# Performer's query walk in pairs of token tiles, with the outputs handed over through ScalarE and GpSimd

**Trace summary.** The page is one execution under the profiler, slowest core; times in us unless marked ns, Lnnn a source line. Parts: engine busy times, 40 slices in busy tenths (PEclk is TensorE's granted clock), DMA queues, the critical chain, the costliest instruction groups (busy, mean ns, idle before and its releaser), DMA issues. The chain is left out here.

```text
span 4427.1 us, 198366 instructions
## 1 busy us (share of the span) xinstructions
PE 4229.7 (96%) x86686; PEld 3276.6 (74%) x86686; DVE 2558.4 (58%) x7442; ACT 2190.1 (49%) x5035; POOL 1672.6 (38%) x2778
## 2 busy tenths in 40 slices
PE   6999999999979999999999999999999999999998
PEld 4666666677657777777777777777777787999998
DVE  5666887766645555665565556556665654432333
ACT  3443443555545555555555556555555553213444
POOL 1102334677653333333333333333333332002555
PEclk8999998999999999999999999999999999999999
DMA  4112110000000000000000000000000001332333
GB/s 112 24 24 55 40 40 7 1 2 1 1 14 4 15 5 16 23 12 8 16 15 6 13 16 16 4 16 16 16 4 16 16 15 35 79 87 60 65 64 56
DMA packets 122697, 114.40 MB, mean 26 GB/s; under 512 B 63974, under 2 KB 110395, under 8 KB 121843
## 3 DMA queue, kind: packets, MB, share of 16 engines
q1 hardware_dynamic: 94447, 66.34, 6.4%
q0 software_dynamic: 16768, 23.59, 3.0%
q10 hardware_dynamic: 10628, 11.80, 1.1%
HBM read 59.76 MB, written 41.48 MB: 23 GB/s over the span
## 5 line engine op out<-in xcount | busy, mean ns | idle before, releaser
L2246 PE MATMUL PS<-th_kT,th_qg 64*64 64x274 f32 (+1 forms) x21120 | 1446.5, 393 | 9.7 <-issue 8.6
L1941 POOL TENSOR_TENSOR th_qg<-th_qT,w_th_th 128x180 f32<-128x180 f32 x1760 | 851.4, 506 | 1364.1 <-PE PS L2246 1354.2
L2137 ACT ACTIVATE th_P<-PS 119x600 f32<-119x600 f32 x880 | 649.7, 738 | 850.6 <-PE PS L2232 850.3
L2246 PEld LDWEIGHTS PS<-th_kT,th_qg 64*64 64x64 f32 (+1 forms) x21120 | 841.1, 132 | 225.3 <-issue 35.2
L2055 DVE TENSOR_REDUCE th_nmx<-PS 125x1 f32<-125x548 f32 x880 | 640.4, 728 | 632.5 <-PE PS L2246 631.5
L2232 PEld LDWEIGHTS PS<-th_mixn,th_P 61*55 61x55 f32 x35200 | 661.7, 125 | 194.8 <-issue 81.2
L2232 PE MATMUL PS<-th_mixn,th_P 61*55 61x60 f32 x35200 | 696.9, 214 | 56.0 <-issue 49.6
L2147 ACT ACTIVATE th_P<-PS,th_nb 125x548 f32<-125x548 f32 x880 | 623.0, 708 | 109.0 <-DVE th_nb L2058 108.8
L1374 POOL TENSOR_SCALAR ga_P<-ga_P,ga_rw 110x110 f32<-110x110 f32 (+4 forms) x240 | 265.4, 1117 | 158.8 <-DVE ga_rw L1542 158.0
L2058 DVE TENSOR_SCALAR th_nb<-th_nmx,w_th_b 125x1 f32<-125x1 f32 x880 | 240.2, 273 | 32.2
L2271 PE MATMUL PS<-th_P,th_v 119*32 119x90 f32 (+1 forms) x11520 | 253.5, 244 | 4.3 <-issue 3.1
(11 more groups left out here) (366 smaller groups left out, 6412.7 us busy)
## 6 DMA issues: line engine op xcount, KB each, us to landing
pf_xT<-pf_spill SPq DMA_DIRECT2D x32, 412.5 KB, 5.4
ex_tokens<-th_xn SPq DMA_DIRECT2D x124, 82.5 KB
pf_spill<-pf_xT SPq DMA_DIRECT2D x16, 412.5 KB, 3.8
ex_turned<-th_rT SPq DMA_DIRECT2D x16, 412.5 KB, 3.1
ex_x<-ex_turned SPq DMA_DIRECT2D x32, 206.2 KB, 4.0
out_h<-X SPq DMA_DIRECT2D x16, 330.0 KB
ex_w<-in_L_ffn_W ACTq DMA_DIRECT2D x18, 288.0 KB
ex_w<-in_L_ffn_W ACTq DMA_DIRECT2D x8, 576.0 KB
```

What stands on the lines that cost most here:

```text
L1941: ins = pool.tensor_tensor(qg[:, m % SB, :, 64 * s:64 * s + HQ].rearrange("p c (h n) -> p c h n", n=QH), qT[:, im % 2, :, at + s * QH:at + ...
L2137: act.activation(P2[:, :, :, at * QT:(at + 1) * QT].rearrange("p t h (s n) -> p s (t h) n", s=2), PS[0:PK, MB:MB + 2, 0:VO].rearrange("p s ...
L2246: ins = pe.matmul(PS[o:w, bank + a, 0:HK], qg[s, p, c, o:w], kT[s, im % 2, c, :], start=c == 0, stop=c == NC - 1)
```

**Old kernel.**

- time, median of 3 runs: 4424.52 us (4421.49 to 4429.08)
- the profiled execution: its time, its span: 4428.94 us, 4427.1 us
- query walk: first and last start of the 80 head maxima (line 863): 376.1 us, 719.3 us
- 640 to 700 us, in the query walk: PE busy: 57.48 us
- the same: VectorE (DVE) busy: 53.35 us
- the same: ScalarE (ACT) busy: 24.41 us
- the same: GpSimd (POOL) busy: 21.85 us
- the same: granted TensorE clock, as a share of full speed: 1.00

**Reference program.**

```python
# per head; m = 44 random features
q1 = ratio * (exp(q @ proj.T - diag(q) - max(q @ proj.T)) + 1e-4)
k1 = ratio * (exp(k @ proj.T - diag(k) - max(all)) + 1e-4)
kv, ksum = einsum('bhnm,bhnd->bhmd', k1, v), sum(k1, axis=n)
z = 1.0 / einsum('bhnm,bhm->bhn', q1, ksum)
out = einsum('bhnm,bhmd->bhnd', q1, kv) * z[..., None]
h = h + out.reshape(B, N, C) @ W_proj + b_proj
```

**Change tried.** The walk after the features goes by pairs of tiles. A pair's numerators (two blocks of 110 columns) and denominators (two more) fill one PSUM bank, `NB`; the last 64 channels of both tiles stand one above the other on 128 partitions of a second bank, `RB`, numerators and denominators beside each other. VectorE takes one reciprocal of 128 x 220 and one of 128 x 110 for a pair, and one product of each size. The last 64 channels' projection uses the lower half of the rows for the first tile and the upper half for the second, with the weights stored in both halves. The bank that held outputs is gone: a pair's outputs go into the two banks of the even query buffer, between the time when its features are subtracted and the next even tile's queries. ScalarE copies both tiles' outputs to `y` in SBUF in one instruction, and Pool adds `y` to the tokens. The bias, which was a row of ones in the projection, is added to the tokens by Pool, one image at a time, in the key walk, after the image is normalised. The projection runs three steps after the queries, where it ran two steps after them, and the walk has one step more.

```diff
+    pf.bp = sb(pf_ctx, "pf_bp", [R, D])
...
-                sp.dma_start(pf.wp[0:D - 128, 1, :], A["L0_attn_W_proj"][128:D]).then_inc(pf_in, 16)
-                sp.dma_start(pf.wp[D - 128:D - 127, 1, :], row(A["L0_attn_b_proj"])).then_inc(pf_in, 16)
+                for a in range(2):
+                    sp.dma_start(pf.wp[a * PC:(a + 1) * PC, 1, :], A["L0_attn_W_proj"][128:D]).then_inc(pf_in, 16)
+                sp.dma_start(pf.bp[:], row(A["L0_attn_b_proj"]).broadcast_to([R, D])).then_inc(pf_in, 16)
...
-        z = sb("z", [128, 2, R])
-        oT = sb("oT", [128, 2, 2, R])
+        z = wz[:].rearrange("p b t h -> p (b t h)")[:, 0:3 * R]
+        oT = sb("oT", [128, 2, 3, R])
+        y = sb("y", [R, 2, 2, D])
...
+                        pool.wait_ge(xn_in, T * (b - 1))
+                        of = X[:, T * (b - 2):T * (b - 1), :]
+                        pool.tensor_tensor(of, of, bp[:].unsqueeze(1).broadcast_to([R, T, D]), ALU.add).then_inc(biased, 1)
...
+                def add(p):
+                    if p >= 0:
+                        of = X[:, 2 * p:2 * p + 2, :]
+                        if p == 0:
+                            pool.wait_ge(biased, B)
+                        pool.wait_ge(ytaken, p + 1)
+                        pool.tensor_tensor(of, of, y[:, p % 2], ALU.add).then_inc(xadd, 1)
...
+                    if u % 2:
+                        add(u // 2 - 3)
+                for p in range(STEPS - 3, STEPS):
+                    add(p)
...
-                def invert(u):
-                    if 0 <= u < NT:
-                        dve.wait_ge(num, u + 1)
-                        dve.reciprocal(z[:, 0, :], PS[:, NB, R:2 * R])
-
-                def divide(u):
-                    if 0 <= u < NT:
-                        dve.reciprocal(z[0:REST, 1, :], PS[REST:128, NB, 2 * R:3 * R]).then_inc(recip, 1)
-                        dve.wait_ge(recip, u + 1)
-                        if u >= 2:
-                            dve.wait_ge(yprod, u - 1)
-                        dve.tensor_tensor(oT[:, u % 2, 0, :], PS[:, NB, 0:R], z[:, 0, :], ALU.mult)
-                        dve.tensor_tensor(oT[0:REST, u % 2, 1, :], PS[0:REST, NB, 2 * R:3 * R], z[0:REST, 1, :], ALU.mult) \
-                           .then_inc(oT_in, 1)
-
-                def add(u):
-                    if 0 <= u < NT:
-                        dve.wait_ge(yprod, u + 1)
-                        dve.tensor_tensor(X[:, u, :], PS[0:R, YB, 0:D], X[:, u, :], ALU.add).then_inc(xadd, 1)
-
-                for s in range(STEPS + 2):
+                def invert(p):
+                    if 0 <= p < STEPS:
+                        dve.wait_ge(num, p + 1)
+                        dve.reciprocal(z[:, 0:2 * R], PS[:, NB, 2 * R:4 * R])
+
+                def divide(p):
+                    if 0 <= p < STEPS:
+                        dve.reciprocal(z[:, 2 * R:3 * R], PS[:, RB, R:2 * R]).then_inc(recip, 1)
+                        dve.wait_ge(recip, p + 1)
+                        if p >= 2:
+                            dve.wait_ge(yprod, p - 1)
+                        dve.tensor_tensor(oT[:, p % 2, 0:2, :].rearrange("p i n -> p (i n)"), PS[:, NB, 0:2 * R], z[:, 0:2 * R], ALU.mult)
+                        dve.tensor_tensor(oT[:, p % 2, 2, :], PS[:, RB, 0:R], z[:, 2 * R:3 * R], ALU.mult).then_inc(oT_in, 1)
+
+                for s in range(STEPS + 3):
                     a, b = 2 * s, 2 * s + 1
                     if a < NT:
                         features(a)
-                    invert(b - 4)
-                    if a < NT:
                         differ(a)
-                    divide(b - 4)
-                    add(a - 4)
+                    invert(s - 2)
                     if a < NT:
                         features(b)
-                    invert(a - 2)
                     if a < NT:
                         differ(b)
-                    divide(a - 2)
-                    add(b - 4)
+                    divide(s - 2)
...
-                            act.wait_ge(num, u - 1)
+                            act.wait_ge(num, u // 2)
...
+                def take_out(p):
+                    if 0 <= p < STEPS:
+                        act.wait_ge(yprod, p + 1)
+                        if p >= 2:
+                            act.wait_ge(xadd, p - 1)
+                        act.activation(y[:, p % 2], PS[0:R, QB0:QB0 + 2, 0:D], ACT.Copy).then_inc(ytaken, 1)
+
+                for s in range(STEPS + 3):
                     a, b = 2 * s, 2 * s + 1
                     if a < NT:
                         square(a)
...
+                    take_out(s - 3)
...
+                    if u % 2 == 0 and u >= 8:
+                        pe.wait_ge(ytaken, u // 2 - 3)
...
-                def numerators(u):
-                    if 0 <= u < NT:
-                        pe.wait_ge(fT_in, u + 1)
-                        if u % T == 0:
-                            pe.wait_ge(kvmade, u // T + 1)
-                        if u >= 1:
-                            pe.wait_ge(oT_in, u)
-
-                        def column(w, j, g, at):
-                            return pe.matmul(PS[32 * g:32 * g + 32, NB, at:at + R], w[:, u // T % 2, j * 32:(j + 1) * 32], fT[:, u % 2, j, :],
+                def numerators(p):
+                    if 0 <= p < STEPS:
+                        pe.wait_ge(fT_in, 2 * p + 2)
+                        pe.wait_ge(kvmade, (2 * p + 1) // T + 1)
+                        if p >= 1:
+                            pe.wait_ge(oT_in, p)
+
+                        def column(w, i, j, g, bank, at):
+                            u = 2 * p + i
+                            return pe.matmul(PS[32 * g:32 * g + 32, bank, at:at + R], w[:, u // T % 2, j * 32:(j + 1) * 32], fT[:, u % 2, j, :],
                                              start=True, stop=True)
 
-                        for j in range(4):
-                            column(kvn, j, j, 0)
-                        for j in range(4):
-                            column(kvd, j, j, R)
-                        for j in range(2):
-                            column(kvn, 4 + j, j, 2 * R)
-                        for j in range(2):
-                            ins = column(kvd, 4 + j, 2 + j, 2 * R)
+                        for i in range(2):
+                            for w, at in ((kvn, i * R), (kvd, (2 + i) * R)):
+                                for j in range(4):
+                                    column(w, i, j, j, NB, at)
+                        for w, at in ((kvn, 0), (kvd, R)):
+                            for i in range(2):
+                                for j in range(2):
+                                    ins = column(w, i, 4 + j, 2 * i + j, RB, at)
                         ins.then_inc(num, 1)
 
-                def project(u):
-                    if 0 <= u < NT:
-                        pe.wait_ge(oT_in, u + 1)
-                        if u >= 1:
-                            pe.wait_ge(xadd, u)
-                        pe.matmul(PS[0:R, YB, 0:D], oT[:, u % 2, 0, :], wp[:, 0, :], start=True, stop=False)
-                        pe.matmul(PS[0:R, YB, 0:D], oT[0:REST + 1, u % 2, 1, :], wp[0:REST + 1, 1, :], start=False, stop=True).then_inc(yprod, 1)
+                def project(p):
+                    if 0 <= p < STEPS:
+                        pe.wait_ge(oT_in, p + 1)
+                        if p < STEPS - 3:
+                            pe.wait_ge(qsub, 2 * (p + 3) + 1)
+                        else:
+                            pe.wait_ge(ytaken, p)
+                        for i in range(2):
+                            half = slice(i * PC, (i + 1) * PC)
+                            pe.matmul(PS[0:R, QB0 + i, 0:D], oT[half, p % 2, 2, :], wp[half, 1, :], start=True, stop=False)
+                        for i in range(2):
+                            ins = pe.matmul(PS[0:R, QB0 + i, 0:D], oT[:, p % 2, i, :], wp[:, 0, :], start=False, stop=True)
+                        ins.then_inc(yprod, 1)
 
                 pe.wait_ge(vsown, B)
-                for s in range(STEPS + 2):
+                for s in range(STEPS + 3):
                     a, b = 2 * s, 2 * s + 1
                     if a < NT:
                         queries(a)
-                    numerators(b - 4)
                     turn_features(a - 2)
-                    project(a - 4)
+                    numerators(s - 2)
                     if a < NT:
                         queries(b)
+                    project(s - 3)
                     turn_features(b - 2)
-                    numerators(a - 2)
-                    project(b - 4)
```

More of the change, by code:

```diff
@@ L313, in _ @@
                 sp.wait_ge(text_in, 16 * (T + 1))
-                sp.wait_ge(pf_in, 16 * 7)
+                sp.wait_ge(pf_in, 16 * 8)
             @block.scalar
@@ L568, in performer @@
     KB0, QB0, XB, VB = 0, 0, 4, 6
-    TB, NB, YB = 4, 6, 7
-    REST = D - 128
+    TB, NB, RB = 4, 6, 7
     PW, HV = 2 * M + 1, HD + 1
     W34, VW = 2 * HV, 4 * HV
```

(17 more changed lines are left out.)

**Predicted.** TensorE's work, 8.06 us a pair, was taken as the bound; with new waits 8.3 us a pair was expected. 40 x 0.4 = 16 us won, less about 3 us at the end, gave 4411 us, range 4399 to 4424.

**After the run.** Change in run time: -0.22%.

The changed kernel takes 4415.83 us (median of 18 runs, 4404.88 to 4422.10) where the kernel before takes 4424.39 us (median of 18 runs beside them): 8.56 us less, a ratio of 0.9978 with a 95% interval of 0.9968 to 0.9988. The profiled execution has a span of 4416.4 us.

| stretch, us | before | after | difference |
|---|---|---|---|
| first key matmul to the first head maximum of the query walk (key walk and run-up) | 307.8 | 312.1 | +4.3 |
| first to last of the 80 head maxima (query walk) | 343.2 | 328.5 | -14.7 |
| last maximum to the next stage's first statistics (run-out) | 19.9 | 25.5 | +5.6 |
| all behind it, which the change does not touch | 3687.9 | 3680.6 | -7.3 |

The account below looks back on a forecast made before the run.

Parts of the forecast that it names:

- the ring: Query walk: waits from numerators over queries, square, Pool's sums, difference and quotients back to numerators, about 8.1 us, little slack.
- TensorE is the real limit, VectorE's relief cannot be cashed in full: Query walk: TensorE's work per pair, 8.48 us falling to 8.06 us, bounds the step.
- The side-by-side halves: Projection in the query walk: two short products become two 64-row halves side by side, saving TensorE 0.42 us a pair.
- ScalarE's copy: Query walk: the next even queries wait for the copy of the outputs, an estimated 0.1 us beyond the turn.
- VectorE drops from 8.3 to 6.3 us a pair: Query walk: reciprocals fall from 3.39 to 2.5 us, two additions of 340 ns leave; VectorE comes off the limit.
- 8.3 us a pair: Query walk: expected step per pair after the change, from 8.69 us; 40 x 0.4 = 16 us won.
- The rival, that the ring through Pool outlasts TensorE's work: Query walk: ring and copy hand-over make a pair 8.95 us, the kernel 4437 us; slower given 0.09.
- the bias additions fit into Pool's idle time: Key walk: 16 bias additions of about 2 us each fit into Pool's idle time.
- The longer end, 3 us: End of walk: ScalarE copy, Pool addition and Pool's now exposed warming power operation cost together about 3 us.

**Why the prediction came out right in direction, and where its sum was off.**

The forecast was 4411 us, 13.5 us less; measured were 4415.83 us, 8.56 us less.

- **Main cause.** The kernel became faster because the walk over the queries did: 328.5 us from first to last maximum after 343.2 us, 14.7 us less. The reciprocal that two tiles' last heads share carries this: with it split in two again and all else of the change kept, the walk took 359.3 us, 16.1 us more than before the change. A pair's step is the longer of TensorE's work and of a ring of waits from numerators over queries, sums, difference and quotients back to the numerators; in the changed kernel the ring is the longer one, and the shared reciprocal shortened it. TensorE's shorter projection added little: with its halves one behind the other the walk took 332.4 us, 3.9 us more. What the two additions taken off VectorE gave by themselves no run shows.
- **TensorE is the real limit, VectorE's relief cannot be cashed in full.** In the kernel before this nearly holds, with 8.48 us of TensorE's own work in a pair's 8.69 us; in the changed kernel it does not. Forecast was TensorE's work at 8.06 us a pair; it measured 7.86 us once nothing stalled. The side-by-side halves were to save 0.42 us a pair; the projection fell from 2 x 0.84 = 1.68 us to 1.16 us, so 0.52 us. Both tiles' numerators, now made together, took 1.26 us instead of 1.40, which the forecast did not have. ScalarE's copy, put at 0.1 us, cost 0.13 us: the even queries start 0.83 us after the features' turn before them begins, where the step behind a turn had started after 0.70 us.
- **VectorE drops from 8.3 to 6.3 us a pair.** The two terms named, 0.9 us of reciprocals and 0.7 us of additions, take 8.3 us only to 6.7. By its busy time VectorE fell from 7.7 us a pair (53.35 of 60 us) to 6.6 (47.34 of 60). It did come off its limit as an engine; its operations stayed on the ring.
- **8.3 us a pair.** Measured: 328.5 us over 39.5 pairs, 8.32 us. The number was met by luck, as errors of opposite sign nearly cancelled. The step that failed here is the ring, put at about 8.1 us with little slack. Without a stall the ring is an estimated 7.66 us, so shorter than put; with the stall, which the forecast did not have, it is 8.37 us and sets the step. The stall is 0.71 us: Pool's addition of the outputs (110 x 384, 0.99 us, both operands in SBUF) runs just when VectorE adds the odd tile's sums to its maxima (110 x 12, both operands in SBUF), which then takes 0.88 us instead of 0.17 us. With Pool's addition delayed by one wait until VectorE's is done, the walk took 310.5 us and the kernel 4402.65 us (ratio to the kernel before 0.9955, 0.9938 to 0.9972). Of the gain that the change could have had, this stall takes 18.0 us in the walk, more than the 14.7 us that the walk kept. In that kernel TensorE sets the step, and its side-by-side halves count for more: with the halves one behind the other, where nothing stalls either, the walk takes 21.9 us longer.
- **The rival, that the ring through Pool outlasts TensorE's work.** It did, by 0.51 us a pair (8.37 against 7.86 us), but not to the 8.95 us that would have made the kernel slower.
- **Another step that failed: the bias additions fit into Pool's idle time.** They were given no cost. They do fit into Pool's time, but the walk over the keys with its run-up took 312.1 us instead of 307.8 us. With the additions left out it took 308.5 us, and in four variants that have them 310.6 to 311.9 us, so they cost 2 to 4 us. Two things beside them became longer: VectorE's weighting of the values, which reads two operands from SBUF, rose from a mean of 354 to 616 ns, and VectorE waited 10.9 us for Pool's reductions where it had waited 3.9 us. Which of the two counts is not shown. What was read as free was one engine's time; what it cost lay on another engine.
- **The longer end, 3 us.** Measured 5.6 us (25.5 after 19.9 us). Of this the warming power operation is now exposed: it starts when the last addition to the tokens has ended and takes 2.96 us, where in the kernel before it lay at 720.95 us, 17 us ahead of the walk's last addition on VectorE. The rest was not taken apart: the granted clock of the last 20 us was 0.50 after 0.60 before, and in five variants with the same run-out code it took 20.4 to 24.7 us, so 0.5 to 4.8 us more than before the change.

The Trainium skill's page "SBUF — State Buffer" states in its section "Who interferes with whom" that a VectorE instruction with two SBUF inputs contends with a GpSimd instruction that reads SBUF, and that a VectorE instruction with at most one SBUF input, outside the two-port modes, does not; in its section "SBUF: two separate sides" it states that whichever of the two starts first holds the shared ports for its whole instruction while the other is blocked. This case's traces agree for Pool's additions: in the pair read in the changed kernel's timeline the small addition ended at 654.09 us, 0.02 us behind Pool's, and with Pool's addition delayed, VectorE's difference of an operand in PSUM and one in SBUF took its usual 0.71 us beside it. By that rule the stall could have been put into the forecast's ring at up to the length of a Pool addition.

The stages behind the walk differ by 7.3 us between the two profiled executions, though no instruction of them changed. The change's own stretches sum to 3.4 us less in that pair; the medians say 8.56 us, with 5.3 us the least that the interval allows. That the stages behind vary from run to run is shown: the next one took 571 us in some traces and 584 to 588 us in others, with the same code. That the difference of the medians holds nothing systematic of them is not shown.

**What to carry to other kernels.**

Moving an elementwise operation to an idle engine was not free here, where both engines read SBUF: look in the timeline at what the other one does at that moment, with how many operands from SBUF, and whether that lies on the path that sets the step. If it does, a wait that moves the operation behind the other engine's can win the time back, as it did here. Where two limits lie close together, as TensorE's work and a ring of waits do here, shortening one alone can give little; an edit that undoes one part can even remove a stall by moving it in time, so read the stalled instruction in every run, and not the total alone.

**What was not expected of the hardware.**

- **A Pool instruction with one tensor operand blocks less.** VectorE's small addition of a tile's sums to its maxima (110 x 12) takes 0.17 us alone. Pool's scaling of `kvn` (a tensor times one value a partition, 0.76 us) ran from 650.21 us beside it in the kernel that had both Pool's addition to the tokens delayed and the last heads' reciprocal split; the small addition took 0.32 us and ended at 650.66 us, 0.31 us ahead of Pool's scaling. In the changed kernel the same holds for all 8 that began beside such a scaling: they ended 0.31 to 0.32 us ahead of it. Beside Pool's additions of two tensors it lasted until they ended, in all 45 cases of that trace. That the other engine is blocked for the whole instruction, as the Trainium skill's page "SBUF — State Buffer" has it in "SBUF: two separate sides", does not hold for this form: here the measurement decides. Why the two forms differ is not shown.

```profile
650.21 0.76 POOL L735 TENSOR_SCALAR pf_kvn<-pf_kvo,pf_scale 88x192 f32<-88x192 f32 x1
...
650.34 0.32 DVE L890 TENSOR_TENSOR pf_dq<-pf_dq,pf_mq 110x12 f32<-110x12 f32 x1 [0.15 <-POOL pf_dq L770]
```

- **Pool loses 6 to 8 us when it changes between its reduction over the partitions and its additions.** In the changed kernel at the end of the key walk (timeline of Pool):

```profile
360.41 2.20 POOL L722 TENSOR_TENSOR X<-X,w_pf_bp 110x960 f32<-110x960 f32 x1 [7.49 <-issue]
368.49 0.38 POOL L718 PARTITION_ALL_REDUCE pf_stab<-pf_top  x1 [5.88 <-issue]
375.99 2.20 POOL L722 TENSOR_TENSOR X<-X,w_pf_bp 110x960 f32<-110x960 f32 x1 [7.12 <-issue]
```

Ahead of these instructions lie 7.49, 5.88 and 7.12 us in which Pool waited for nothing that the profile shows. The last image's reduction came 2.8 us after its data (368.49 us against 365.72 us, when VectorE's last step before it ended), where in the kernel before it came 0.1 us after them (361.05 against 360.95 us). The Trainium skill's "GPSIMD Engine Reference", section "Instruction dispatch", tells of a load of some 6 us at the first call of freshly loaded code; the gaps here are of that size, but they come back at each of these changes.

- **TensorE's clock falls to its lower level in the run-out.** In the changed kernel (span; busy of PE, PEld, DVE, ACT, POOL; granted clock, DMA share, GB/s, in the row below) the granted clock is 0.50 (1.2 GHz) from 715.8 to 735.8 us, where TensorE has few products left and waits for quotients and copies between them; between 640 and 700 us, with 56.28 of 60 us busy, it is 1.00 (2.4 GHz).

```profile
715.80:735.80 20.00, 12.51 (x114) 8.89 (x103) 5.63 (x9) 3.08 (x5) 6.17 (x6) 0.50 0.00 1
```
